# The copies that bring an attention group's blocks into place: three of four on SyncE's queue, or all four on GpSimd's

**Profile.** One profiled execution on the slowest core, in us unless ns is written; L12 is line 12 of the kernel. 1 busy time (PEld: TensorE's weight loads), 2 busy tenths in 40 slices (PEclk: granted clock), 3 DMA queues, 4 the chain that ended last, 5 costly groups with the idle time before them and its releaser, 6 DMA issues.

```text
span 938.0 us, 16408 instructions
## 1 busy us (share of the span) xinstructions
PE 829.5 (88%) x5233; PEld 665.7 (71%) x5234; DVE 569.8 (61%) x1668; ACT 345.0 (37%) x945; POOL 351.9 (38%) x357
## 2 busy tenths in 40 slices
PE   1999999886898999697569999999979979999997
PEld 1787877654787999586458878866456747777786
DVE  4655888655486887358769989572534334443343
ACT  3333443333232333022358878421543222221211
POOL 7300345456565677676423220000373003334000
PEclk9999999996998999798689999999999979999999
DMA  9326111787986543554788887001523003331222
GB/s 344 83 91 180 40 53 41 254 275 216 251 222 206 170 131 111 197 196 122 148 178 183 192 164 242 2 1 31 184 102 126 1 23 107 100 95 58 90 86 94
DMA packets 62563, 126.37 MB, mean 135 GB/s; under 512 B 17105, under 2 KB 41002, under 8 KB 59840
## 3 DMA queue, kind: packets, MB, share of 16 engines
q1 hardware_dynamic: 45007, 77.85, 27.8%
q0 software_dynamic: 16960, 45.35, 16.9%
q10 hardware_dynamic: 512, 2.13, 1.1%
HBM read 87.39 MB, written 43.30 MB: 139 GB/s over the span
## 4 chain that ended last, share of the span: by engine, by line
PE 59%; DVE 13%; DMA 12%; issue 5%; ACT 4%; SPq 4%; POOL 3%; DVEq 0%; POOLq 0%; ACTq 0%
PE ps L471 18%; PE ps L808 11%; PE ps L839 7%; DMA big<-big 4%; PE ps L818 3%; PE ps L829 2%; PE ps L2561 2%; PE ps L2606 2%; POOL sent_d L910 2%; PE ps L2435 2%; SPq L1098 1%; DMA mid<-sent_d 1%; PE ps L2300 1%; DVE early L1975 1%; DMA big<-in_cache,win_i 1%
## 5 line engine op out<-in xcount | busy, mean ns | idle before, releaser
L910 POOL DMA_INDIRECT sent_d<-mid,slot_i x88 | 98.3, 1117 | 110.8 <-DVE mid L630 62.4
L852 ACT ACTIVATE early<-ps 128x256 f32<-128x256 f32 x134 | 51.5, 384 | 180.3 <-PE ps L818 180.1
L839 PE MATMUL ps<-early 96*128 (+1 forms) x346 | 98.6, 386 | 0.2
L870 DVE TENSOR_TENSOR early<-early,ps 128x96 f32<-128x96 f32 (+1 forms) x134 | 37.3, 279 | 100.7 <-ACT early L858 82.3
L901 POOL DMA_INDIRECT back_d<-early,mid x78 | 77.6, 995 | 38.6 <-issue 27.7
L505 DVE TENSOR_TENSOR hidl<-work,hidh 128x512 fp32r<-128x512 f32 (+1 forms) x56 | 38.8, 692 | 84.4 <-ACT hidh L498 84.4
L808 PE MATMUL ps<-big,early 128*128 x380 | 83.5, 344 | 3.3 <-issue 1.7
L511 ACT ACTIVATE work<-ps 128x512 f32<-128x512 f32 (+1 forms) x56 | 33.4, 596 | 135.7 <-PE ps L471 135.5
L901 POOL DMA_INDIRECT back_d<-big,mid x39 | 38.4, 985 | 113.1 <-DVE big L884 108.6
L808 PEld LDWEIGHTS ps<-big,early 128*128 128x128 f32 x380 | 70.9, 201 | 10.1 <-issue 4.8
L808 PE MATMUL ps<-early 128*128 x156 | 56.3, 485 | 4.6 <-ACT early L852 4.4
(11 more groups left out here) (438 smaller groups left out, 2008.3 us busy)
## 6 DMA issues: line engine op xcount, KB each, us to landing
mid<-sent_d SPq DMA_DIRECT2D x117, 130.0 KB
big<-back_d SPq DMA_DIRECT2D x8, 512.0 KB
mid<-back_d SPq DMA_DIRECT2D x8, 512.0 KB, 7.7
early<-back_d SPq DMA_DIRECT2D x16, 256.0 KB, 3.4
early<-early SPq DMA_DIRECT2D x18, 176.0 KB
big<-big SPq DMA_DIRECT2D x18, 176.0 KB
early<-in_w SPq DMA_DIRECT2D x3, 1024.0 KB, 13.8
big<-in_gate SPq DMA_DIRECT2D x1, 3072.0 KB, 10.7
```

The costliest lines, as they stand in the source:

```text
L839: last = nc.tensor.matmul(ps[:, 6 + j % 2, 0:D], L.hTb[j % len(L.hTb)][0:f1 - f0, h * P:(h + 1) * P], L.down[0:f1 - f0, h, bass.ds(owners[ ...
L852: nc.scalar.activation(L.yTb[b % ring_y], ps[:, b % 2, 0:2 * P], ACT.Copy).then_inc(s["turn_sb"], 1)
L870: nc.vector.tensor_tensor(L.hb[j % ring_h], L.sgb[j % 2], ps[:, 2 + j % 2, F:2 * F], ALU.mult)\
L910: nc.gpsimd.indirect_dma_start(out=sent_d, out_offset=bass.IndirectOffsetOnAxis(ap=L.slot_i[:, i:i + 1], axis=0), in_=L.rows[c][:, t, n, : ...
```

**Starting point.**

- median of 3 runs: 938.27 us (935.98 to 942.89)
- profiled execution: its time, its span: 939.83 us, 938.0 us
- busy in the span: TensorE, VectorE, ScalarE, GpSimd: 829.5, 569.8, 345.0, 351.9 us
- SyncE's queue (q1): MB, share of 16 engines: 77.85, 27.8%
- GpSimd's queue (q0): MB, share of 16 engines: 45.35, 16.9%

**Task.**

```python
def _L2_cond_ref(x, Wq, Wk, Wv, Wo, ..., k_blocks, v_blocks, block_tables, kv_lens):
    ...                       # q, k, v: projections of x; RMS norm and rotation of q and k
    pos = kv_lens[:, None] + jnp.arange(Tx, dtype=jnp.int32)
    slot = pos // BLOCK
    off = pos % BLOCK
    blk = jnp.take_along_axis(block_tables, slot, axis=1)
    k_blocks = k_blocks.at[blk, :, off, :].set(k.transpose(0, 2, 1, 3))
    v_blocks = v_blocks.at[blk, :, off, :].set(v.transpose(0, 2, 1, 3))
    k_all = k_blocks[block_tables]...
    v_all = v_blocks[block_tables]...
    scores = jnp.einsum('bghtd,bgsd->bghts', qg, k_all) * SCALE
    allowed = (kpos[None, None, :] <= pos[:, :, None]) & (kpos[None, None, :] > pos[:, :, None] - WINDOW)
    p = jax.nn.softmax(jnp.where(allowed[:, None, None, :, :], scores, -jnp.inf), axis=-1)
    o = jnp.einsum('bghts,bgsd->bghtd', p, v_all)
    ...                       # output projection

x = x + _L0_ffn_ref(_L0_cond_ref(x, ...), ...)
x = x + _L1_ffn_ref(_L1_cond_ref(x, ...), ...)
x = x + _L2_ffn_ref(_L2_cond_ref(x, ...), ...)
x = x + _L3_ffn_ref(_L3_cond_ref(x, ...), ...)
```

**Modification.** GpSimd issues all four copies of each group, with the same sizes, sources and destinations; SyncE issues none and waits for the copies of two groups only ahead of its weight load. The counts of the semaphores follow: the copies of a group count on the semaphore of its new rows, and those of group 0 on four that are free. GpSimd's copies of group 2 now stand ahead of its memset of `pickw`. Nothing is added to or taken from what is copied.

```diff
--- before.py
+++ after.py
@@ -924,8 +924,7 @@
         SC = 1.0 / 16.0
         block = ctx.enter_context(nc.Block())
 
-        SPQ = 3
-        TURNED, LATER = 16 * SPQ, 16 * (BPT - SPQ)
+        TURNED = 16 * BPT
 
         def loaded(j):
             return 16 * (blocks_from(j) + len(range(j, NT, GRING)))
@@ -945,22 +944,17 @@
         def landed(j):
             return 16 * len(range(j, NBK, ORING))
 
-        FIRST = ("x", "w0", "w2")
-        FIRST_DONE = {name: 32 for name in FIRST}
-        FIRST_LATER = (("castb", 80),)
+        FIRST = (("castb", 80), ("seggot", 48), ("sent", NCH * HALF_SENT + 16), ("sent_late", NCH * HALF_SENT + 16))
+
+        def got_new(g):
+            return landed(g % TPC) + 16 * (g // TPC + 1) + TURNED * (g // TPC if g % TPC else max(g // TPC - 1, 0))
 
         def turned(g):
-            return loaded(g % TPC) + TURNED * (g // TPC + (1 if g % TPC else 0))
-
-        def got_new(g):
-            return landed(g % TPC) + 16 * (g // TPC + 1) + LATER * (g // TPC if g % TPC else max(g // TPC - 1, 0))
-
-        def turned_later(g):
-            return landed(g % TPC) + 16 * (g // TPC + 1) + LATER * (g // TPC + (1 if g % TPC else 0))
+            return landed(g % TPC) + 16 * (g // TPC + 1) + TURNED * (g // TPC + (1 if g % TPC else 0))
 
         L1.into0, L1.gone0 = [0] * AHEAD, [0] * ORING
-        L3.into0 = [turned(NT - TPC + j) for j in range(AHEAD)]
-        L3.gone0 = [turned_later(NT - TPC + j) for j in range(ORING)]
+        L3.into0 = [loaded(j) for j in range(AHEAD)]
+        L3.gone0 = [turned(NT - TPC + j) for j in range(ORING)]
         gu3 = a["gu3"].rearrange("p (g k n) -> p g k n", g=2, k=KD)
 
         def rows_of_down3(f0, f1):
@@ -1083,23 +1077,8 @@
                 sp.dma_start(gback[i % GRING].rearrange("p (k n) -> p k n", k=K1),
                              back_d.rearrange("(i p k) n -> i p k n", p=P, k=K1)[i]).then_inc(rows_back(i)[0], 16)
 
-            for g in range(NT):
-                t = g % TPC
-                if g == 2:
-                    sp.wait_ge(s["qsb_ready"], NCH)
-                sp.wait_ge(s["gone%d" % t], got_new(g))
-                if g >= KV2:
-                    sp.wait_ge(s["o_ps"], O_CREDIT + BPT * (g - KV2 + 1))
-                if g == 0:
-                    for q, name in enumerate(FIRST):
-                        sp.dma_start(*rows_of(0, q)).then_inc(s[name], 16)
-                    continue
-                for q in range(SPQ):
-                    sp.dma_start(*rows_of(g, q)).then_inc(s["into%d" % t], 16)
-            sp.wait_ge(s["into%d" % (LAST_MID % TPC)], turned(LAST_MID))
-            sp.wait_ge(s["gone%d" % (LAST_MID % TPC)], turned_later(LAST_MID))
-            sp.wait_ge(s["into%d" % ((LAST_MID - 1) % TPC)], turned(LAST_MID - 1))
-            sp.wait_ge(s["gone%d" % ((LAST_MID - 1) % TPC)], turned_later(LAST_MID - 1))
+            sp.wait_ge(s["gone%d" % (LAST_MID % TPC)], turned(LAST_MID))
+            sp.wait_ge(s["gone%d" % ((LAST_MID - 1) % TPC)], turned(LAST_MID - 1))
             sp.dma_start(mid[:, 0:4096], a["l2w"][:, 1536:5632]).then_inc(s["l2w"], 16)
             sp.wait_ge(s["o_ps"], O_CREDIT + BPT * (NT - KV2 + 2))
             sp.dma_start(sgu, gu3[:, :, :, E3 * F3:N3]).then_inc(s["shared3"], 16)
@@ -1195,13 +1174,10 @@
                 p0, half = window(g)
                 pool.wait_ge(s["gold%d" % t], 16 * (TPC + g // TPC + 1))
                 if g == TPC:
-                    for name in FIRST:
-                        pool.wait_ge(s[name], FIRST_DONE[name])
-                    for name, count in FIRST_LATER:
+                    for name, count in FIRST:
                         pool.wait_ge(s[name], count)
                 elif g > TPC:
-                    pool.wait_ge(s["into%d" % t], turned(g - TPC))
-                    pool.wait_ge(s["gone%d" % t], turned_later(g - TPC))
+                    pool.wait_ge(s["gone%d" % t], turned(g - TPC))
                 gather((early, big, mid)[half][p0:p0 + BPT * WB, 0:ROW], newblk, new_i[0:BPT * WB, g:g + 1], s["gone%d" % t],
                        bounds_check=SEGS - 1, oob_is_err=False)
 
@@ -1210,7 +1186,7 @@
                 pool.wait_ge(s["gone%d" % t], got_new(g))
                 if g >= KV2:
                     pool.wait_ge(s["o_ps"], O_CREDIT + BPT * (g - KV2 + 1))
-                for q in range(SPQ, BPT):
+                for q in range(BPT):
                     pool.dma_start(*rows_of(g, q)).then_inc(s["gone%d" % t], 16)
 
             def add_pairs(c):
@@ -1252,13 +1228,13 @@
                 new_rows(g)
             nc.gpsimd.memset(Qbd, 0.0).then_inc(s["qzero"], 1)
             pool.wait_ge(s["gone0"], got_new(0))
-            for q, (name, _) in enumerate(FIRST_LATER):
-                pool.dma_start(*rows_of(0, SPQ + q)).then_inc(s[name], 16)
+            for q, (name, _) in enumerate(FIRST):
+                pool.dma_start(*rows_of(0, q)).then_inc(s[name], 16)
             turn_rows(1)
             old_rows(4)
             pool.wait_ge(s["qkv_end"], 1)
+            turn_rows(2)
             nc.gpsimd.memset(pickw, 0.0).then_inc(s["qzero"], 1)
-            turn_rows(2)
             old_rows(5)
             new_rows(4)
             old_rows(6)
@@ -2380,13 +2356,9 @@
             def keys(n):
                 g, q = n // BPT, n % BPT
                 if g == 0:
-                    if q < SPQ:
-                        pe.wait_ge(s[FIRST[q]], FIRST_DONE[FIRST[q]])
-                    else:
-                        pe.wait_ge(s[FIRST_LATER[q - SPQ][0]], FIRST_LATER[q - SPQ][1])
+                    pe.wait_ge(s[FIRST[q][0]], FIRST[q][1])
                 elif q == 0:
-                    pe.wait_ge(s["into%d" % (g % TPC)], turned(g))
-                    pe.wait_ge(s["gone%d" % (g % TPC)], turned_later(g))
+                    pe.wait_ge(s["gone%d" % (g % TPC)], turned(g))
                 t = g % KV2
                 for h in range(2):
                     last = nc.tensor.transpose(ps[:, n % 2, h * HK:(h + 1) * HK], kv2[t][0:HK, q, h, 0:KW],
```

**Effect.** The edit cost 0.66% of the run time.

With all four copies on GpSimd's queue the kernel took 947.87 us in the median of 24 runs (943.19 to 952.9), and the kernel before, run beside it, 942.5 us (935.98 to 950.61). The ratio is 1.0066, with a 95% interval of 1.0047 to 1.0084: slower by about 6.2 us. The prediction had 934 us, with a range of 927 to 947.

A forecast was written before the change was run, and what follows sets the result against it. The prediction took the attention's compute chain to set the pace, except for two waits for data totalling 7.4 us. It summed 938.3 - 6.7 + 2.5 = 934 us, range 927 to 947.

The forecast's parts named there:

- 6.7 us won at group 2: Attention, first keys of group 2: copies land near 470 us, before TensorE wants them at 476.8, so the wait goes.
- 2.5 us given back: Attention, around groups 5 to 9: 2 to 3 us of new waits, entered in the sum as 2.5.
- the bytes stay the same: Attention's transfers: same bytes on engines 0.79 to 0.91 busy, so later groups' transfers hardly come 7 us sooner; 2 to 3 us of waits.
- the wait at group 2: Attention, first keys of group 2: TensorE's 6.66 us wait for data was to go.
- The reason given: Group 2's copies share DMA engines with gathers for groups 4 to 6; in one queue they stand ahead; 6.7 us won.
- The 7.4 us of waits: Attention: waits of 6.66 us at group 2 and 0.76 us at group 8, taken as all that can be won.
- GpSimd's issues don't bind: GpSimd, each group: three more issues, 2.8 us; its step grows from about 3.5 to 6.3 us, under the group's 7.8.
- The other side: Attention: less full engines or late gathers, about 9 us of transfers per group, near 950 us; slower by over 1%: chance 0.20.

The follow-up runs named there:

- the shifted kernel: The changed kernel with 60 small matmuls and their weight loads added to TensorE's stream ahead of the last turn of queries; 941.99 us in one run.

**Why the prediction was wrong.**

The prediction was 934 us: 6.7 us won at group 2, 2.5 us given back. The kernel became 6.2 us slower (947.87 us, ratio 1.0066).

**What failed: "the bytes stay the same", so that only 2 to 3 us come back.** This is the main cause of the outcome as far as the runs show it. The bytes stayed the same, the engine time that they take didn't, and instructions and data came late for it. With all copies on GpSimd's queue the transfers between 455 and 600 us took 122.1 us of 16 engines instead of 107.6; in the other kernel with all copies there (120 instructions more) it was 80.4% of the stretch instead of 84.2, and in the kernels with 45 to 64 of the 64 copies on SyncE's queue, and nothing added, 69.6 to 74.2%. A copy went in packets of 4096 bytes at 358 ns instead of pairs of 2048 bytes at 155 ns, 6.1 us more for all copies, and the gathers' packets slowed from 1131 to 1228 ns. The stage's engines were already busy for 0.8 to 0.9 of the time, and first to last keys took 135.8 us instead of 129.4. Four copies in one queue aren't dear by themselves: with all four of a group on SyncE's queue, and only the gathers on GpSimd's, the kernel took 1.0001 of the time before. That the bytes of the copies are what is paid for is shown: with an eighth of them, and the same issues in the same order, the attention took 118.8 us (926.84 us in all), and with three quarters of them the mean of ten runs was that of the kernel before (940.56 and 940.53 us). How engine time turns into time isn't: of 14.5 us 6.4 were paid, and with the least of it, 69.6%, nothing was won.

**How it was paid was not foreseen at all.** Only 1.9 us were waits for data. 11.9 us were six stalls of TensorE inside runs of matmuls, 256 of its instructions apart or a multiple of it. With 120 instructions put into its stream ahead of the attention, the two large stalls that were left lay exactly 120 instructions earlier in the work than two of these block ends: they are late fetches of its instructions, which travel as packets of 16 KB on the same DMA engines, and each stall ended 1.3 to 1.8 us after such a packet. In the four kernels with at most one copy of four on GpSimd's queue (and in one of them group 2's other three) there were 0.6 to 1.9 us of them, with all copies there 11.9 us, 3.4 us with the shifted instructions, 9.0 us at three quarters of the bytes, and 0.2 us at an eighth. But the stalls aren't a cost of their own on top: in the shifted kernel they fell to 3.4 us, waits for data rose to 10.5 us, and the attention became only 1.6 us shorter.

**What held: the wait at group 2 goes.** It went from 6.66 us to nothing. The reason given, that its copies no longer share the engines with gathers of later groups, was not tested by itself. **Its worth didn't hold.** With group 2 alone moved to GpSimd's queue and everything else as before, the attention gained 2.4 us and the kernel took 0.9982 of the time before (0.995 to 1.0013), as 2.2 and 2.7 us of waits came up at groups 4 and 5. With the whole change, the waits for data went from 7.7 to 1.9 us and the gain was lost to the stalls. The 7.4 us of waits of the kernel before were read as the only places where transfers bind; in fact the groups behind were just in time, because group 2's wait had given them time. Without nearly all bytes of the copies the attention took 118.8 us, so the transfers cost the kernel before 10.6 us and not 7.4.

**What held: GpSimd's issues don't bind.** The prediction put three more issues at 2.8 us for each group; four together took 2.34 us, and GpSimd kept idle time (3.64 us ahead of one gather). With its issues kept and seven eighths of the copies' bytes left out, the attention fell by 17.0 us, which shows the same.

**The other side.** The prediction named, as the way to the other side, one queue that keeps the engines less full (or gathers that GpSimd issues late), and about 950 us. The time came near that, but for the opposite reason, so the nearness is luck: the engines were fuller, 0.91 instead of 0.81 between 466 and 590 us, at the same 186 GB/s.

**What stays open.** Why instructions come late with the copies on GpSimd's queue is not separated: longer packets, or the deep single queue. The packets of instructions started up to 0.2 us after the block before was used up (2.2 us after TensorE had stopped at the longest stall, with three quarters of the bytes); whether they stood in a queue till then or were asked for late, the traces don't show. The Trainium skill says in "DMA: Bandwidth & Descriptors", section "Queues, rings and completion order", that each engine takes turns between its queues packet by packet. By that rule an instruction packet waits at most for one packet of each other queue; no run here shows how long one waited. It isn't separated either how much of the 6.4 us is the dearer copies and how much the strict order of copies behind gathers in one queue: cutting bytes eases both.

**What to carry to other kernels.**

Moving a transfer to another engine's queue isn't neutral in bytes' cost: compare the packets' sizes and times and the share of 16 engines for the same MB, above all where the DMA share is already over 0.8. A wait that is taken away at one group is worth only what the groups behind are early; look at whether they were just in time because of it. And where "issue" stalls of TensorE lie a fixed distance apart in its instruction count (here 256), look for late instruction fetches: find the instruction packets in the DMA view, and see whether each stall ends shortly after one.

**What the runs showed of the hardware that was not expected.**

- TensorE's instructions come in packets of 16 KB over the shared DMA engines, one for 256 instructions. With the engines 0.91 busy TensorE stood still for them for up to 2.84 us (once for 5.36 us with three quarters of the bytes), and it went on 1.3 to 1.8 us after the packet had ended.
- The same copy of 176 KB is 88 packets of 2048 bytes on SyncE's queue and 44 of 4096 bytes on GpSimd's, and the latter took some 15% longer per byte (358 against 2 x 155 ns).
- A copy on SyncE's queue whose source runs over 11 rows reported from 11 of 16 engines, and one over 5 rows from 5, so a mean share of 16 engines can hide that some are full.
